# Attention projections as three rounded products, softmax normalised ahead of the transposes, LSTM weights loaded later

### What is the reference?

```python
h = _ln(relu(x @ ew1 + eb1) @ ew2 + eb2, eg, ebeta)
q, k, v = split(h @ aiw + aib, 3)                     # 256 features each
attn = softmax(einsum('bhqd,bhkd->bhqk', q, k) * SCALE, axis=-1)
o = einsum('bhqk,bhkd->bhqd', attn, v)
h = o @ aow + aob
hf = _lstm_dir(h, wif, whf, bf)                       # 49 steps
hb = _lstm_dir(h[:, ::-1], wibk, whbk, bbk)[:, ::-1]
mem = concatenate([hf, hb], axis=-1)
g = sigmoid(relu(mem @ sw1 + sb1) @ sw2 + sb2) * tanh(relu(mem @ tw1 + tb1) @ tw2 + tb2)
out = _ln(relu(g @ dw1 + db1) @ dw2 + db2, dg, dbeta) # weighted by the router and summed over experts
```

### Which lines change?

The q, k and output projections (all but the last chunk's output) replace each float32 product by three rounded ones on high and low halves. ScalarE makes the high halves and GpSimd the low ones. The softmax is divided by its sum before the transposes: VectorE sums over the keys and takes the reciprocal of 16 columns, GpSimd multiplies; the product with `onesbd` and the reciprocal of 196 columns go. The transposes lag the scores by two slots instead of one. The output projection moves from the third slot of a chunk to the fourth. The high halves lie in the LSTM weights' memory, so that these load after the last k projection. In the LSTM h is turned by four ordinary products of half width in place of two transposes.

```diff
-    name, of = (("q", c + 1), ("k", c + 1), ("o", c - 1), ("v", c + 1))[p]
+    name, of = (("q", c + 1), ("k", c + 1), ("v", c + 1), ("o", c - 1))[p]
+LAG = 2
+PROBS = LAG + 1
+SETS = 4
...
+                sp.wait_ge(proj_kept, e * ALL_KEPT + KEPT["k", 1, NCH - 1])
                 sp.wait_ge(ro.sem, ro.before(1))
...
+                def three_products(o, w_hi, w_lo, x_hi, x_lo):
+                    for k in (0, 1):
+                        mm(o, rounded(w_hi(k)), rounded(x_hi(k)), k == 0, False)
+                        mm(o, rounded(w_hi(k)), rounded(x_lo(k)), False, False)
+                        last = mm(o, rounded(w_lo(k)), rounded(x_hi(k)), False, k == 1)
+                    return last
...
                 def turn_probs(u, half):
-                    st = pr[u % 2]
-                    pe.wait_ge(st.sem, st.after(half_slots, ("exp", "turned0")[half], u // 2))
+                    st = pr[u % SETS]
+                    if u and half == 0:
+                        before = pr[(u - 1) % SETS]
+                        pe.wait_ge(before.sem, before.after(part_slots, "turned1", (u - 1) // SETS))
+                    pe.wait_ge(st.sem, st.after(part_slots, ("scaled", "turned0")[half], u // SETS))
...
                 def weigh(u):
...
-                    for r in range(4):
-                        last = mm(ps[32 * r:32 * r + 32, 5, 4 * T:8 * T], const["onesbd"],
-                                  probT[u % 2][:, 2 * r:2 * r + 2, :])
...
                 for u in range(SCORE_SLOTS):
                     beside = slot_projections(u // PAIRS, u % PAIRS)
-                    if u:
-                        turn_probs(u - 1, 0)
+                    if u >= LAG:
+                        turn_probs(u - LAG, 0)
                     scores(u)
                     for x in beside[:1]:
                         project(*x)
-                    if u:
-                        turn_probs(u - 1, 1)
+                    if u >= LAG:
+                        turn_probs(u - LAG, 1)
+                    if u > LAG:
+                        weigh(u - LAG - 1)
                     for x in beside[1:]:
                         project(*x)
-                    if u:
-                        weigh(u - 1)
...
                     def turn_h():
                         pe.wait_ge(h_new, e * T + t + 1)
                         for k in (0, 1):
-                            turned = pe.transpose(ps[:, 4, k * P:(k + 1) * P], hstep[:, k * P:(k + 1) * P], ident)
+                            for h in (0, 1):
+                                at = k * P + 64 * h
+                                turned = mm(ps[64 * h:64 * h + 64, 4, k * P:(k + 1) * P], hstep[:, at:at + 64], ident)
...
# VectorE, slot(u)
-                    if u >= 2:
-                        finish_pair(u - 2)
...
                     V.tensor_reduce(mx4, scores4(), AX.X, ALU.max).then_inc(st.sem, 1)
+                    dve.wait_ge(st.sem, st.after(part_slots, "max", u // SETS))
+                    V.tensor_tensor(prob[u % PROBS][:, :, 0:T].rearrange("p (r g) t -> p r g t", r=4), scores4(),
+                                    mx4.unsqueeze(3).broadcast_to([P, 4, 4, T]), ALU.subtract).then_inc(st.sem, 1)
                     for x in beside[:1]:
                         v_keep(*x)
...
+                    dve.wait_ge(st.sem, st.after(part_slots, "exp", u // SETS))
+                    V.tensor_reduce(tot[u % 2], prob[u % PROBS][:, :, 0:T], AX.X, ALU.add).then_inc(st.sem, 1)
+                    dve.wait_ge(st.sem, st.after(part_slots, "total", u // SETS))
+                    V.reciprocal(tot[u % 2], tot[u % 2]).then_inc(st.sem, 1)
+                    if u > LAG:
+                        keep_pair(u - LAG - 1)
...
# ScalarE, slot(u)
-                    if u:
-                        turned(u - 1, 0)
+                    if u >= LAG:
+                        turned(u - LAG, 0)
+                    act.wait_ge(st.sem, st.after(part_slots, "shift", u // SETS))
+                    A(prob[u % PROBS][:, :, 0:T], prob[u % PROBS][:, :, 0:T], ACT.Exp).then_inc(st.sem, 1)
                     for x in beside[:1]:
                         keep(*x)
-                    if u:
-                        turned(u - 1, 1)
-                    act.wait_ge(st.sem, st.after(half_slots, "shift", u // 2))
-                    A(prob[u % 2][:, :, 0:T], prob[u % 2][:, :, 0:T], ACT.Exp).then_inc(st.sem, 1)
+                    if u >= LAG:
+                        turned(u - LAG, 1)
                     for x in beside[1:]:
                         keep(*x)
+                    if u % PAIRS == 2:
+                        if u // PAIRS + 2 < NCH:
+                            round_hid(u // PAIRS + 2)
+                        if u // PAIRS:
+                            round_ot(u // PAIRS - 1)
...
# GpSimd, in each slot
+                    x = prob[u % PROBS][:, :, 0:T]
+                    G.tensor_tensor(x, x, tot[u % 2].unsqueeze(2).broadcast_to([P, NH, T]),
+                                    ALU.mult).then_inc(st.sem, 1)
+                    if u % PAIRS == 2:
+                        if u // PAIRS + 2 < NCH:
+                            rest_hid(u // PAIRS + 2)
+                        if u // PAIRS:
+                            rest_ot(u // PAIRS - 1)
```

More of the change, by code:

```diff
@@ L69 @@
 SPLIT_W = DEC_W // SPLIT_STEPS
-CONST_COLS = [("ident", P), ("par", 2), ("onesbd", 32)]
+CONST_COLS = [("ident", P), ("par", 2)]
 def width(cols):
@@ L111 @@
 ENC_STEPS = "w1 relu w2 bias square var sqrt recip norm affine"
-PAIR_STEPS = "scores max shift exp turn0 turned0 turn1 turned1"
-SUM_STEPS = "pv recip norm"
+PAIR_STEPS = "scores max shift exp total recip scaled turn0 turned0 turn1 turned1"
+SUM_STEPS = "pv kept"
 DEC_STEPS = ("mhi mlo s1 srelu shi slo t1 trelu thi tlo s2 sig t2 tanh gate ghi glo d1 drelu dhi dlo route kept "
@@ L166, in build @@
         lstm_sb = sb("lstm_sb", [P, LSTM_COLS])
+        enc_sb = sb("enc_sb", [P, width(ENC_COLS)])
         xn = sb("xn", [P, N])
@@ L236, in build @@
         en = [Steps(sem(f"enc_step{c}"), ENC_STEPS, done=1) for c in S8]
-        pr = [Steps(sem(f"pair_step{s}"), PAIR_STEPS) for s in (0, 1)]
+        pr = [Steps(sem(f"pair_step{s}"), PAIR_STEPS) for s in range(SETS)]
         proj_run, proj_kept, v_kept = sem("proj_run"), sem("proj_kept"), sem("v_kept")
@@ L260, in build @@
         v_cleared = sem("v_cleared")
+        qk_hi, qk_lo = sem("qk_hi"), sem("qk_lo")
+        aow_rounded, aow_rest = sem("aow_rounded"), sem("aow_rest")
+        hid_rounded, hid_rest = sem("hid_rounded"), sem("hid_rest")
+        ot_rounded, ot_rest = sem("ot_rounded"), sem("ot_rest")
         c_new, ig_new = sem("c_new"), sem("ig_new")
@@ L301, in build @@
         dec_wh = views(w_high, DEC_COLS[:6])
-        (kz1, prob0, prob1, pt0, pt1, rec0, rec1, vodd, mx0, mx1, ot0, ot1), att_end = carve(
-            memory, 0, 4 * CH, NH * TP, NH * TP, NH * T, NH * T, 4 * T, 4 * T, BC * 8 * 32, NH, NH, 2 * CH, 2 * CH)
+        (kz1, prob0, prob1, prob2, pt0, pt1, vodd, mx0, mx1, tot0, tot1, ot0, ot1, ot_hi, aow_hi, aow_lo), att_end = carve(
+            memory, 0, 4 * CH, NH * TP, NH * TP, NH * TP, NH * T, NH * T, BC * 8 * 32, NH, NH, NH, NH, 2 * CH, 2 * CH,
+            2 * CH, 2 * DF, 2 * DF)
+        (w_qk, hid_hi, hid_lo), _ = carve(lstm_sb, 0, 4 * DF, 2 * CH, 2 * CH)
+        w_qk3 = w_qk.rearrange("p (k n) -> p k n", k=2)
+        aiw3 = enc["aiw"].rearrange("p (k n) -> p k n", k=2)[:, :, 0:2 * DF]
         assert att_end <= 4 * N
@@ L309, in build @@
         kz = [v.rearrange("p (m b o t) -> p m b o t", m=2, b=BC, o=2) for v in (kz0, kz1)]
-        prob = [v.rearrange("p (h t) -> p h t", h=NH) for v in (prob0, prob1)]
+        prob = [v.rearrange("p (h t) -> p h t", h=NH) for v in (prob0, prob1, prob2)]
         probT = [v.rearrange("p (h bt) -> p h bt", h=8) for v in (pt0, pt1)]
-        rec = [rec0, rec1]
+        tot = [tot0, tot1]
         mx = [mx0, mx1]
@@ L528, in project @@
                                       tile(ot[c % 2], k), k == 0, k == 1)
+                    elif name == "o":
+                        pe.wait_ge(aow_rest, e + 1)
+                        pe.wait_ge(ot_rest, e * (NCH - 1) + (c + 1))
+                        held(pe)
+                        last = three_products(bank(6 + m), lambda k: aow_hi[:, k * DF + m * P:k * DF + (m + 1) * P],
+                                              lambda k: aow_lo[:, k * DF + m * P:k * DF + (m + 1) * P],
+                                              lambda k: tile(ot_hi, k), lambda k: tile(ot[c % 2], k))
                     elif name == "v":
@@ L540, in project @@
                         if (name, m) == ("q", 0):
[L541 to L544, removed]
+                            pe.wait_ge(qk_lo, e + 1)
+                            pe.wait_ge(hid_rest, e * NCH + (c + 1))
+                            held(pe)
+                        at = (DF if name == "k" else 0) + m * P
```

(109 more changed lines are left out.)

21 lines of the change are left out of this document (9 added, 12 removed).

### What did one profiled run look like?

How to read it: one execution, slowest core, us unless ns; L and a number is a source line. 1 busy time by engine, 2 the same in 40 slices (tenths; PEclk the granted TensorE clock), 3 DMA queues, 4 the chain that set the end, 5 groups by cost and what they waited for, 6 DMA issues and landing times.

```text
span 3353.4 us, 59279 instructions
## 1 busy us (share of the span) xinstructions
PE 3116.5 (93%) x22704; PEld 1671.3 (50%) x22704; DVE 1838.7 (55%) x2669; ACT 1427.5 (43%) x2752; POOL 312.7 (9%) x841
## 2 busy tenths in 40 slices
PE   8539999999998999999999999999999998999996
PEld 4225653333795553333696553333497563333396
DVE  3675764444366774444356774444455775444445
ACT  2636542222466552222356653222356653222354
POOL 0010001111100001111100001111200000111100
PEclk9759999999998999999999999999999999999998
DMA  3001000000001001000001001000001000000000
GB/s 142 0 7 51 3 30 14 0 0 0 1 1 58 3 2 42 0 0 0 0 1 57 2 3 42 0 0 0 0 1 58 2 2 25 0 0 0 0 1 20
DMA packets 6881, 47.49 MB, mean 14 GB/s; under 512 B 672, under 2 KB 1320, under 8 KB 5032
## 3 DMA queue, kind: packets, MB, share of 16 engines
q1 hardware_dynamic: 6696, 44.85, 3.4%
HBM read 43.24 MB, written 1.61 MB: 13 GB/s over the span
## 4 chain that ended last, share of the span: by engine, by line
PE 86%; DVE 7%; ACT 5%; issue 1%; DMA 0%; POOL 0%; SPq 0%; POOLq 0%; DVEq 0%; ACTq 0%
PE ps L385 80%; PE ps L571 4%; DVE memory L724 2%; PE ps L653 2%; DVE memory L878 1%; DVE memory L729 1%; ACT memory L1049 0%; ACT memory L1188 0%; ACT hidden L1121 0%; DVE memory L895 0%; DVE memory L891 0%; ACT L1043 0%; ACT memory L1043 0%; ACT memory L1144 0%; DMA mixed<-in_patches 0%
## 5 line engine op out<-in xcount | busy, mean ns | idle before, releaser
L385 PE MATMUL ps<-lstm_sb,hidden 128*64 128x512 f32 x6272 | 1389.1, 595 | 6.7 <-POOL hidden L1320 6.7
L385 PEld LDWEIGHTS ps<-lstm_sb,hidden 128*64 128x64 f32 x6272 | 433.0, 136 | 824.9 <-issue 750.2
L1210 ACT ACTIVATE hidden<-ps 128x512 f32<-128x512 f32 x196 | 117.0, 597 | 729.6 <-PE ps L385 729.6
L936 DVE TENSOR_TENSOR cell<-cell,hidden 128x256 f32<-128x256 f32 x196 | 83.3, 425 | 342.7 <-ACT hidden L1210 342.7
L878 DVE RECIPROCAL memory<-ps 128x196 f32<-128x196 f32 x128 | 176.9, 1382 | 149.6 <-PE ps L385 148.8
L924 DVE COPY ps<-bias 128x1024 f32<-128x1024 f32 x200 | 243.1, 1217 | 0.0
L385 PE MATMUL ps<-lstm_sb_rounded,hidden_rounded 128*128 128x392 f32 x768 | 230.1, 348 | 2.2 <-ACT memory L1043 2.2
L385 PE MATMUL ps<-hidden,enc_sb 128*128 128x392 f32 x512 | 200.6, 520 | 15.9 <-ACT vbd L1167 12.8
L938 DVE TENSOR_TENSOR hidden<-hidden 128x256 f32<-128x256 f32 x196 | 83.3, 425 | 211.1 <-ACT hidden L1212 211.1
L385 PE MATMUL ps<-mixed_rounded,hidden_rounded 128*128 128x392 f32 x576 | 176.5, 372 | 22.7 <-DVE memory_rounded L976 17.9
L1314 POOL COPY memory<-hidden 128x128 f32 (+1 forms) x196 | 80.8, 412 | 1210.3 <-DVE hidden L949 1210.3
(11 more groups left out here) (254 smaller groups left out, 4409.6 us busy)
## 6 DMA issues: line engine op xcount, KB each, us to landing
lstm_sb<-in_lstmw SPq DMA_DIRECT2D x4, 4096.0 KB, 12.8
dec_sb<-in_decw SPq DMA_DIRECT2D x4, 1926.5 KB, 7.0
memory<-in_patches SPq DMA_DIRECT2D x4, 1568.0 KB, 14.9
enc_sb<-in_encw SPq DMA_DIRECT2D x4, 1416.0 KB, 10.8
mixed<-in_patches SPq DMA_DIRECT2D x4, 784.0 KB, 16.0
bias<-in_lstmb SPq DMA_DIRECT2D x4, 512.0 KB, 13.5
out<-acc SPq DMA_DIRECT2D x1, 1568.0 KB, 5.1
lstm_sb<-in_tokw SPq DMA_DIRECT2D x1, 676.5 KB
```

Source lines behind the costliest of these rows:

```text
L385: return pe.matmul(o, l, r, start=start, stop=stop, **kw)
L936: V.tensor_tensor(cell[:, :], cell[:, :], gate[:, DF:2 * DF], ALU.mult).then_inc(c_new, 1)
L1210: A(gate[:, 0:2 * DF], ps[:, 2 * par, :], ACT.Sigmoid).then_inc(gates, 1)
```

### How fast was the old version?

| what | value |
| --- | --- |
| time, median of 3 runs | 3353.91 us |
| profiled execution: its own time, span | 3356.21 us, 3353.4 us |
| busy: TensorE, VectorE, ScalarE, GpSimd | 93%, 55%, 43%, 9% |
| granted TensorE clock, attention stretch 350 to 450 us | 1.00 of full speed |
| share of the ending chain: TensorE, VectorE, ScalarE | 86%, 7%, 5% |
| scores of the first v slot read to scores of the next slot (414.10 to 420.37 us) | 6.27 us |
| one half of a q, k or output projection, first product to the next work (409.42 to 410.84 us) | 1.42 us |
| sums by `onesbd`, first product to the next work (413.07 to 413.51 us) | 0.44 us |
| turning half a slot until the scores after it start (413.51 to 414.10 us) | 0.59 us |
| rounded product of 392 columns in the decoder, from one start to the next (960.30 to 960.48 to 960.66 us) | about 0.177 us |
| subtraction L895; reciprocal L878; its product L881 | 0.98; 1.38; 0.36 us |
| copy of a turned half L1175; of a q half L1161, from start to next start | 0.49; 0.49 us |
| one LSTM step (turn to turn, 705.53 to 712.91 us) | 7.38 us |
| next product after the turn starts at | 705.89 us |

### What was predicted before the run?

It took a loop through ScalarE's copy of the second turned half, not TensorE's work, to bound attention slots; 3354 - 4 (slots) + 26 (ends) - 8 (LSTM) = 3368 us. It predicted 3366 us, range 3305 to 3410.

### What happened to the run time?

Slower: a run takes 4.2% more time than it did.

The changed kernel takes 3497.64 us (median of four runs, 3495.12 to 3499.53) against 3353.72 us before. The ratio is 1.0424, with a 95% interval of 1.0407 to 1.044: 144 us slower.

What follows compares the result with a forecast made beforehand.

Steps and rivals of the forecast that it cites:

- TensorE's own work falls to about 4.0 us per slot: Middle of attention: TensorE's work per slot falls from 5.20 to 4.04 us, worth some 120 us over 128 slots.
- another loop eats it: Loop through ScalarE's copy of the second turned half: slots 5.1 us, k and v 5.8; only -4 us in all.
- The output slot goes round in the same 5.1 us, so a chunk takes 21.8 us: Middle of attention: a chunk of four slots takes 21.8 us against 21.9, nearly nothing gained.
- Ahead of the first q product 3 us per expert: Start of attention: GpSimd's 1.85 us pass and a 0.9 us rounding stand ahead, costing 3 us per expert.
- The end of attention 2 us per expert: Last slot: a sum, scaling and reciprocal more and the slow reciprocal less, costing 2 us.
- 0.4 us more in each of the last chunk's slots: Last chunk's bare slots: each rises by about 0.4 us, 1.6 us together.
- The LSTM turn gives 8 us: LSTM: four half-wide products take 0.43 us against 0.36 but may close a 0.1 us gap; 196 steps, about -8 us.
- The late weight load costs nothing: LSTM weights loaded later: some 30 us of attention are left to cover the load, so no cost.
- The other side: slots at VectorE's 4.5 us and a kernel near 3290 us: Attention slots: looser ScalarE hand-over leaves VectorE's 4.5 us loop, kernel near 3290 us; chance of faster 0.31.
- The direction: Whole kernel: slower, chance 0.55, against 0.31 for faster and 0.14 for the same.
- the forecast loss was 26 us at the ends of attention: Both ends of attention over four experts: first q product, last slot and last chunk's bare slots cost +26 us.

### Why was the prediction right and wrong?

The main cause of the 144 us is one wait: the rounded output projection needs the low half of its input (what is left of the attention output after rounding), and that is made too late. A pair of heads is weighted three slots after its scores, so the last pair of a chunk is weighted in the third slot of the next one; only then can VectorE copy it, ScalarE round it and GpSimd subtract, behind another rounding and another subtraction for the hidden chunk. The output projection stands right behind the scores of the very next slot, and everything behind it in TensorE's program waits with it, 4.55 us. All waits for this low half add up to 112 us, and after each of the twenty stands of 4.55 us the granted clock was 0.50, so that the first six products took 2.09 us instead of 1.15. With the output projection alone put back to float32 the kernel took 3366.3 us instead of 3497.6. With the two passes merely swapped, so that the low half came 1.8 us earlier, it took 3455.8.

Point by point:

- *TensorE's own work falls to about 4.0 us per slot, worth 120 us, but another loop eats it.* The second half is right, and the loop is the one named: scores, maximum, subtraction, exponential, first projection copy, copy of the turned half, turning, next scores. The q, k and v slots were forecast at 5.1, 5.8 and 5.8 us and came at 5.09, 5.82 and 5.94. The chain of what released what shows it in a q slot of the changed kernel. L1235 is the exponential, and the "issue" behind it the time that it runs; L1198 is the first projection copy, L1226 the copy of the turned half, L603 the turning, L397 the scores and L919 the next maximum:

```profile
396.41 0.04 ACT memory L1235
...
396.58 0.61 issue
397.19 0.57 ACT dec_sb L1198
397.76 0.39 ACT memory L1226
398.15 0.04 issue
398.19 0.66 PE ps L603 x4
398.85 0.61 PE ps L397 x32
...
399.48 0.99 DVE memory L919
```

  With the copy of the second turned half moved ahead of the exponential (output projection in float32) q and k slots fell to 4.41 us and the kernel to 3313.1; with every projection back in float32, and the copy where the change has it, the slots did not move at all and the kernel took 3340.6. So in the changed kernel the cheaper products were not on the path of a q or k slot. The size of TensorE's own work was wrong: it is the 4.41 us that the slots took with the copy moved, when nothing but TensorE set them, not 4.04. Six rounded products took 1.15 us in a half and not 1.06, so a half saves 0.27 us and not 0.36, and turning and weighting take some 0.15 us more in their new order. That error cost the forecast nothing, since the other loop is longer.
- *The output slot goes round in the same 5.1 us, so a chunk takes 21.8 us.* This is the step that failed. The forecast costed GpSimd's passes only ahead of the first q product, and treated the output slot like a q slot without following when its input is ready: the wait for the low half stands in its sum at nothing. The chunk took 27.3 us: five output slots per expert at 10.47 us and one at 7.23 where 5.09 was meant, 29 us per expert (5 x 5.38 + 2.14) and 116 us in all. The 5.38 us are the wait of 4.55 and about 1.42 for the low clock, less 0.59, the room that TensorE's 4.50 us of work leave in 5.09. The rest of the 131 us that float32 in that projection gave back lies at the end of attention, where the last such wait is 2.50 us.
- *Ahead of the first q product 3 us per expert.* The mechanism was right, the size too small: TensorE waits 6.29 us there, against 0.75 before, for affine, rounding and low half in turn, 22 us more in all where 12 was reckoned; with float32 in place of the rounded q and k products too, the kernel gained 26 over the one with the output projection alone put back.
- *The end of attention 2 us per expert, and 0.4 us more in each of the last chunk's slots, which have no projection beside them.* The end came to 6.6 us, part of it the last output projection's wait, and the granted clock was 0.50 for 20 us from the last slots on (504.4 to 524.7 us in the first expert), where before it was 0.50 for some 14 us in two pieces (468.2 to 478.5, 488.7 to 492.1 us). The three steps from scores to scores in the last chunk went the other way: 15.6 us against 17.4 before. The first chunk of an expert, which the forecast does not have, fell from 25.9 to 23.4 us.
- *The LSTM turn gives 8 us.* Four half-wide products take 0.48 us until the next product starts, where the two transposes took 0.36, but the rest of the step falls from 7.02 to 6.87 us: a step is 7.35 us instead of 7.38, and the LSTM of an expert 1.8 us shorter, 7 us in all. Right in direction and size, though the forecast's own terms (0.43 - 0.36 - 0.1 us in 196 steps) make 6 us and not 8. Why the rest of the step is shorter no run shows.

```profile
707.90 0.65 PE L397 MATMUL ps<-const_sb,hstep 128*64 128x128 f32 x8
708.38 7.04 PE L397 MATMUL ps<-lstm_sb,hidden 128*64 128x512 f32 x32
...
715.25 0.65 PE L397 MATMUL ps<-const_sb,hstep 128*64 128x128 f32 x8
```

- *The late weight load costs nothing.* It is issued at 487.6 us, lands 13.5 to 13.9 us later and is needed at 536.8. Right.
- *The other side: slots at VectorE's 4.5 us and a kernel near 3290 us.* That did not happen here. When ScalarE's order let them, the q and k slots went to 4.41 us, below the 4.5 named as VectorE's limit, and TensorE held them there; the kernel then took 3313 us with a float32 output projection.

The direction was forecast, but not for the main reason: the forecast loss was 26 us at the ends of attention, 14 in all, and 116 us of the measured 144 lie in the output slots. The measured 3497.6 us lie 88 us above the top of the range, 3410. That the kernel with the output projection put back came so near the sum of 3368 us (3366.3) is in part luck. In its profile the scores of the four experts are 19 us shorter, where the chunks and bare slots were put at 2 us longer; the stretches ahead of the first scores are some 25 us longer and not 12, and those from the last scores to the LSTM 13 and not 8.

### What carries over to other kernels?

When work is moved off the busiest engine, list each new intermediate and follow it in time: which engine's queue makes it, behind what, and when the engine that needs it, working through its program in order, comes to it. A cheaper product is worth nothing if its preparation ends later than the product it replaces could have started. And before costing savings on the busiest engine, go once round every loop that crosses engines: in this kernel the place of one copy in ScalarE's order was worth 53 us (3366.3 to 3313.1 us), and only with that copy moved could cheaper products shorten a slot (4.41 us in the q and k slots against 4.92 in the output slot, whose products were float32). Even there their estimated 29 us in the q and k slots are about what they cost elsewhere, 26 us.

### What did the runs show of the hardware?

A stand of TensorE can cost more than its length. After 4.55 us of waiting the granted clock was 0.50 for the next 2.09 us, in which six products ran that took 1.15 us at a clock of 1.00. After waits of 2.76 us, in the kernel with the two passes swapped, it fell in some slots and not in others, 8.72 against 7.26 us with the same work. The Trainium skill, "TensorE: Matmul & The Clock Gate", Part 1, says that the engine falls to 1.2 GHz when idle and is released by activity, and that the moment of the release varies from run to run. The trace agrees on the first, with 0.50 after the stand and 1.00 again within the slot. Here the moment of the fall varied within one run: after equal waits one slot kept 1.00 and another averaged 0.80.

GpSimd worked twice as much as before (638.9 against 312.7 us busy) beside VectorE, and two of VectorE's passes kept their length: the maximum took 968 ns after and 962 before, the subtraction 976 ns in both. In the trace after, the 44 of 128 subtractions that overlap one of GpSimd's passes of attention took 976 ns too. The Trainium skill, "SBUF — State Buffer", Who interferes with whom, says that a `tensor_reduce` never contends with GpSimd on this chip and that a `tensor_tensor` contends with GpSimd's reads when both its inputs are in SBUF. The maximum is a `tensor_reduce`, and the subtraction reads one input from PSUM, so neither should have slowed, and these rows agree.
